# Two output channels per pointwise product, and the rounding of the depthwise sums moved to ScalarE

### What does this kernel compute?

```python
def conv_preact_0(x, d):              # x is _gn(x)
    sim = einsum('bchw,nc->bnhw', x / norm(x), d / norm(d))
    dist = (1.0 - sim) * 0.5
    replace = (min(dist) < 0.625)
    return x * (1 - replace) + d[argmin(dist)] * replace

def conv_preact_1(x, ...):            # x is _gn(x)
    out = conv(sign(x), sign(w_dw), 3x3, groups=512)
    out = batchnorm(out, g1, b1, m1, v1)
    out = conv(sign(out), sign(w_pw), 1x1)
    return batchnorm(out, g2, b2, m2, v2)

x = x + conv_preact_0(_gn(x), negative_dict)
x = x + conv_preact_1(_gn(x), ...)
```

### What does the change do?

Pointwise weights become fp16 and hold two output channels, the sign of one plus 1/1024 of the sign of the other; a product (four matmuls) then gives both. VectorE rounds the first channel out into `whole` (`split_pair`), TensorE subtracts it in PSUM with a matmul by a negative identity (`take_whole_off`), and VectorE adds each channel to X (`add_first`, `add_second`). The rounding of the depthwise lower part goes to ScalarE, as a copy into fp8 with a scale, and its subtraction to TensorE (`take_lower_off`). The norms reach pixels on partitions by four transposes and a reduction on VectorE. The choice of rows is one instruction shorter. X is loaded and stored in halves of a block throughout. Setup prepares the packed weights and the points of rounding; small setup tiles share memory with others.

```diff
-PARTS = [2 if b % NU == NU - 1 else 1 for b in range(NB)]
+PARTS = [2] * NB
...
 def product_step(q, u, m):
 
     if q < NI - 2 or (q < NI - 1 and u < NU - 1):
-        return STEPS * (q + 1) + 9 + 2 * KC * (u + 1) + m // 2 * 2
+        return STEPS * (q + 1) + 9 + 2 * KC * (u + 1) + 2 * m
     if q < NI - 1:
-        return STEPS * NI + 8 + m // 4
-    return STEPS * NI + 9 + KC * (u + 1) + m // 2
+        return STEPS * NI + 8 + m
+    return STEPS * NI + 9 + KC * (u + 1) + m
+
+
+def first_add_step(q, u, m):
+
+    step = product_step(q, u, m)
+    return step + (3 if step < STEPS * NI + 8 and m % 2 == 0 else 1)
...
-        pw = sb("pw", [P, KC, C], FP8)
+        pw = sb("pw", [P, KC, 2, P], FP16)
...
+            pool.tensor_scalar(minus16[:], ident[:], -1.0, None, ALU.mult).then_inc(pool_setup, 1)
+            pool.tensor_scalar(minus_units[:], ident[:], -1.0 / UNIT, None, ALU.mult).then_inc(pool_setup, 1)
...
+            def round_lower(q, i):
+
+                act.wait_ge(dw_ok, q * CS + i + 1)
+                a.activation(lower[:, i % 2], dwp[i % 2][:], ACT.Copy, scale=UNIT,
+                             saturate=False).then_inc(lower_ok, 1)
+
...
+                for q, i in UNITS.get(step - 1, []):
+                    round_lower(q, i)
...
+            v.scalar_tensor_tensor(pw[:].rearrange("p k j c -> p (k j) c"), sign_pairs[:, :, 1], 1.0 / PACK,
+                                   sign_pairs[:, :, 0], ALU.mult, ALU.add)
...
-                v.tensor_copy(n2[:, g % 2], misc[:, 0:NT]).then_inc(norm_used, 1)
+                v.reduce_sum(n2[:, g % 2], misc[:].rearrange("p (t c) -> p t c", t=NT), AX.X).then_inc(norm_used, 1)
...
-                dve.wait_ge(pick, 4 * g + 1)
-                v.scalar_tensor_tensor(taken[:], q_min[:], Q_FACTOR, n2[:, s], ALU.mult,
-                                       ALU.is_lt).then_inc(pick, 1)
-                dve.wait_ge(pick, 4 * g + 2)
-                v.tensor_scalar(kept[:, s], taken[:], -1.0, 1.0, ALU.mult, ALU.add).then_inc(pick, 1)
-                v.scalar_tensor_tensor(row_at[:, s], top_at[:, s, :, 0], 1.0, taken[:], ALU.add,
-                                       ALU.mult).then_inc(pick, 1)
+                dve.wait_ge(pick, 3 * g + 1)
+                v.scalar_tensor_tensor(kept[:, s], q_min[:], Q_FACTOR, n2[:, s], ALU.mult,
+                                       ALU.is_ge).then_inc(pick, 1)
+                dve.wait_ge(pick, 3 * g + 2)
+                v.scalar_tensor_tensor(row_at[:, s], kept[:, s], float(ND), top_at[:, s, :, 0], ALU.mult,
+                                       ALU.max).then_inc(pick, 1)
...
-            def round_lower(q, i):
-
-                dve.wait_ge(dw_ok, q * CS + i + 1)
-                at_least(dve, mid_ok, 2 * (q * CS + i - 1))
-                v.tensor_scalar(lower[:, i % 2], dwp[i % 2][:], ROUND, ROUND, ALU.add,
-                                ALU.subtract).then_inc(lower_ok, 1)
-
-            def take_lower_off(q, i):
-
-                dve.wait_ge(lower_ok, q * CS + i + 1)
-                v.tensor_tensor(dwp[i % 2][:], dwp[i % 2][:], lower[:, i % 2],
-                                ALU.subtract).then_inc(upper_ok, 1)
-
-            def finish(q, u, m):
-
-                n = m % KC
-                dve.wait_ge(pw_ok, 2 * CS * q + 2 * KC * u + m + 1)
-                dve.wait_ge(bias_ok, q * CS + KC * u + n + 1)
-                xv = X[:, q % 2, n, px(u + m // KC * NU)]
-                v.scalar_tensor_tensor(xv, pwp[m % 2][:], bn_i[:, 1, n:n + 1], xv, ALU.mult,
-                                       ALU.add).then_inc(out_ok, 1)
+            def split_pair(q, u, m):
+
+                n, j = q * CS + KC * u + m, m % 2
+                dve.wait_ge(pw_ok, n + 1)
+                at_least(dve, first_ok, n - 1)
+                at_least(dve, rest_ok, n - 1)
+                v.tensor_scalar(whole[:, j], pwp[j][:], round_at[:, j:j + 1], round_at[:, j:j + 1], ALU.add,
+                                ALU.subtract).then_inc(whole_ok, 1)
+
+            def add_first(q, u, m):
+
+                n, k = q * CS + KC * u + m, 2 * (m % 2)
+                dve.wait_ge(whole_ok, n + 1)
+                dve.wait_ge(bias_ok, q * CS + KC * u + k + 1)
+                xv = X[:, q % 2, k, px(u + m // 2 * NU)]
+                v.scalar_tensor_tensor(xv, whole[:, m % 2], bn_i[:, 1, k:k + 1], xv, ALU.mult,
+                                       ALU.add).then_inc(first_ok, 1)
+
+            def add_second(q, u, m):
+
+                n, k = q * CS + KC * u + m, 2 * (m % 2) + 1
+                dve.wait_ge(rest_ok, n + 1)
+                dve.wait_ge(bias_ok, q * CS + KC * u + k + 1)
+                xv = X[:, q % 2, k, px(u + m // 2 * NU)]
+                v.scalar_tensor_tensor(xv, pwp[m % 2][:], bn_packed[:, k:k + 1], xv, ALU.mult,
+                                       ALU.add).then_inc(second_ok, 1)
 
...
-                for q, i in UNITS.get(step - 1, []):
-                    round_lower(q, i)
-                for q, u, m in PRODUCTS.get(step - 1, []):
-                    finish(q, u, m)
-                for q, i in UNITS.get(step - 1, []):
-                    take_lower_off(q, i)
+                for q, u, m in FIRST_ADDS.get(step, []):
+                    if (q, u, m) not in SPLITS.get(step, []):
+                        add_first(q, u, m)
+                for q, u, m in SPLITS.get(step, []):
+                    split_pair(q, u, m)
+                for q, u, m in SECOND_ADDS.get(step, []):
+                    add_second(q, u, m)
...
                 if g < BLOCKS:
                     where(g, t)
+                for q, u, m in FIRST_ADDS.get(step, []):
+                    if (q, u, m) in SPLITS.get(step, []):
+                        add_first(q, u, m)
...
-                    last = t_.matmul(misc[:, t:t + 1], sq_sum[:, g % 2, t * P:(t + 1) * P], ones[:],
-                                     start=True, stop=True)
+                    last = t_.transpose(misc[:, t * P:(t + 1) * P], sq_sum[:, g % 2, t * P:(t + 1) * P],
+                                        ident[:])
...
+            def take_lower_off(q, i):
+                pe.wait_ge(lower_ok, q * CS + i + 1)
+                t_.matmul(dwp[i % 2][:], minus_units[:], lower[:, i % 2], start=False, stop=True,
+                          skip_group_check=True).then_inc(upper_ok, 1)
+
...
             def pointwise(q, u, m):
 
-                n = m % KC
+                n, j = q * CS + KC * u + m, m % 2
                 if m == 0:
                     pe.wait_ge(mid_ok, 2 * (q * CS + KC * (u + 1)))
-                pe.wait_ge(out_ok, 2 * CS * q + 2 * KC * u + m + 1)
+                at_least(pe, second_ok, n - 1)
                 for k in range(KC):
-                    last = t_.matmul(pwp[m % 2][:], pw[:, k, n * P:(n + 1) * P],
-                                     mid[:, u % 2, k, m // KC], start=(k == 0), stop=(k == KC - 1))
+                    last = t_.matmul(pwp[j][:], pw[:, k, j], mid[:, u % 2, k, m // 2], start=(k == 0),
+                                     stop=(k == KC - 1))
                 last.then_inc(pw_ok, 1)
 
+            def take_whole_off(q, u, m):
+                pe.wait_ge(whole_ok, q * CS + KC * u + m + 1)
+                t_.matmul(pwp[m % 2][:], minus16[:], whole[:, m % 2], start=False, stop=True,
+                          skip_group_check=True).then_inc(rest_ok, 1)
+
...
+                for q, i in UNITS.get(step - 1, []):
+                    take_lower_off(q, i)
+                for q, u, m in SPLITS.get(step, []):
+                    take_whole_off(q, u, m)
```

More of the change, by code:

```diff
@@ L63 @@
 BASE = 128.0
+UNIT = 2.0 ** -9
 ROUND = 1.5 * 2 ** 23
+PACK = 1024.0
 CS = NU * KC
-PARTS = [2 if b % NU == NU - 1 else 1 for b in range(NB)]
+PARTS = [2] * NB
 ORDER = [u + h * NU for u in range(NU) for h in range(2)]
@@ L108 @@
 BIASES = by_step((bias_step(q, i), (q, i)) for q in range(NI) for i in range(CS))
-PRODUCTS = by_step((product_step(q, u, m), (q, u, m)) for q in range(NI) for u in range(NU)
-                   for m in range(2 * KC))
+PAIRS = [(q, u, m) for q in range(NI) for u in range(NU) for m in range(KC)]
+PRODUCTS = by_step((product_step(*pair), pair) for pair in PAIRS)
+SPLITS = by_step((product_step(*pair) + 1, pair) for pair in PAIRS)
+FIRST_ADDS = by_step((first_add_step(*pair), pair) for pair in PAIRS)
+SECOND_ADDS = by_step((product_step(*pair) + 2, pair) for pair in PAIRS)
 def stat_step(p, n):
@@ L165, in conv_net @@
         halves = sb("halves", [P, 2, 2, ROWS + 1, W], BF16)
-        lower = sb("lower", [P, 2, BP], BF16)
+        lower = sb("lower", [P, 2, BP], FP8)
+        whole = sb("whole", [P, 2, BP], FP16)
         mid = sb("mid", [P, 2, KC, 2, BP], FP8)
@@ L173, in conv_net @@
         ident16 = sb("ident16", [P, P], BF16)
-        ones = sb("ones", [P, 1], FP32)
+        minus16 = sb("minus16", [P, P], FP16)
+        minus_units = sb("minus_units", [P, P], FP16)
+        ones16 = sb("ones16", [P, 1], FP16)
```

(117 more changed lines are left out.)

### Where does the old version spend its time?

One profiled execution on the slowest core, in us unless ns is written; L12 is line 12 of the kernel. 1 busy time (PEld: TensorE's weight loads), 2 busy tenths in 40 slices (PEclk: granted clock), 3 DMA queues, 4 the chain that ended last, 5 costly groups with the idle time before them and its releaser, 6 DMA issues.

```text
span 2742.4 us, 45760 instructions
## 1 busy us (share of the span) xinstructions
PE 2656.1 (97%) x14192; PEld 1412.1 (51%) x14192; DVE 2472.9 (90%) x5575; ACT 2101.0 (77%) x3270; POOL 2194.0 (80%) x2189
## 2 busy tenths in 40 slices
PE   3989999999999999999999999999999999999989
PEld 1445555555555555555555555555555555555543
DVE  6998999899999999999989999999999989988877
ACT  5777787787878778787777778788787777878765
POOL 2878888788888888888888888887888888888865
PEclk9999999999999999999999999999999999999999
DMA  8344566556656555665665655665665665644334
GB/s 299 97 132 132 202 205 205 198 192 213 214 188 212 200 203 198 221 204 185 215 208 191 227 197 196 205 215 185 215 214 186 210 209 196 206 161 149 122 117 154
DMA packets 244676, 526.29 MB, mean 192 GB/s; under 512 B 22209, under 2 KB 22209, under 8 KB 244418
## 3 DMA queue, kind: packets, MB, share of 16 engines
q1 hardware_dynamic: 201792, 389.07, 39.8%
q0 software_dynamic: 40960, 134.25, 16.5%
q10 hardware_dynamic: 1682, 0.04, 0.0%
HBM read 389.06 MB, written 135.27 MB: 191 GB/s over the span
## 4 chain that ended last, share of the span: by engine, by line
PE 84%; DVE 6%; issue 3%; POOL 3%; DMA 2%; ACT 2%; SPq 0%; ACTq 0%; DVEq 0%; POOLq 0%
PE dwp L945 16%; PE pwp L957 15%; PE sim L901 14%; PE sim L903 14%; PE sim L902 14%; PE back L925 7%; PE misc L887 3%; DMA x_next<-in_x 2%; POOL rows L427 1%; DVE bn L648 1%; PE misc L914 1%; DVE X L773 1%; DVE X L751 1%; POOL g_lo L394 1%; DVE back L743 1%
## 5 line engine op out<-in xcount | busy, mean ns | idle before, releaser
L901 PE MATMUL sim<-dT_hi,g_hi 128*128 128x512 f16 x2048 | 776.1, 379 | 18.5 <-POOL g_lo L394 13.3
L903 PE MATMUL sim<-dT_hi,g_lo 128*128 128x512 f16 x2048 | 776.6, 379 | 0.0
L902 PE MATMUL sim<-dT_lo,g_hi 128*128 128x512 f16 x2048 | 776.5, 379 | 0.0
L516 ACT ACTIVATE sq_ring<-X,aff_q 128x512 f32<-128x512 f32 x512 | 411.9, 805 | 455.0 <-POOL sq_sum L387 455.0
L394 POOL TENSOR_TENSOR g_lo<-g_ring,g_hi 128x512 f16<-128x512 f32 x512 | 594.6, 1161 | 203.8 <-ACT g_hi L511 201.2
L427 POOL DMA_INDIRECT rows<-table,row_at x512 | 494.0, 965 | 254.3 <-DVE row_at L735 119.2
L945 PE MATMUL dwp<-plane,diag 128*128 128x512 bf16 x2304 | 547.3, 382 | 7.7 <-POOL plane L417 6.3
L716 DVE MAX8 tops<-sim 128x8 f32<-128x512 f32 x512 | 354.9, 693 | 149.4 <-PE sim L903 148.8
L957 PE MATMUL pwp<-mid,pw 128*128 128x512 fp8e4 x2048 | 483.8, 379 | 0.4 <-ACT mid L553 0.4
L503 ACT ACTIVATE g_ring<-X,aff_g 128x512 f32<-128x512 f32 x512 | 411.5, 804 | 79.0 <-POOL g_lo L394 77.3
L523 ACT ACTIVATE g_sel<-X,aff 128x512 f32<-128x512 f32 x512 | 411.1, 803 | 20.4 <-DVE back L743 20.0
(11 more groups left out here) (92 smaller groups left out, 3354.3 us busy)
## 6 DMA issues: line engine op xcount, KB each, us to landing
x_next<-in_x SPq DMA_DIRECT2D x448, 256.0 KB, 5.8
X<-in_x SPq DMA_DIRECT2D x96, 1024.0 KB, 6.8
out<-X SPq DMA_DIRECT2D x96, 1024.0 KB, 6.1
X<-in_x SPq DMA_DIRECT2D x64, 512.0 KB, 5.8
out<-X SPq DMA_DIRECT2D x64, 512.0 KB, 3.5
rows<-table,row_at POOLq DMA_INDIRECT x512, 5.6
rows<-in_L_conv_negative_dict SPq DMA_DIRECT2D x1, 1024.0 KB, 6.0
X<-in_L_conv_w_pw SPq DMA_DIRECT2D x1, 1024.0 KB, 8.9
```

Source lines behind the costliest of these rows:

```text
L516: a.activation(sq_ring[:, k % 2], X[:, slot(g), k, block_px(g)], ACT.Square, bias=aff_q[:, slot(g), 1, k:k + 1], scale=aff_q[:, slot(g), 0 ...
L901: t_.matmul(sim[t % 2][:], g_h, dT_hi[:, k], start=(k == 0), stop=False)
L902: t_.matmul(sim[t % 2][:], g_h, dT_lo[:, k], start=False, stop=False)
L903: last = t_.matmul(sim[t % 2][:], g_l, dT_hi[:, k], start=False, stop=(k == KC - 1))
```

### How fast was the old version?

| | |
|---|---|
| time, median of 3 runs | 2745.17 us (2742.18 to 2746.7) |
| profiled execution, its own time | 2744.24 us |
| its span in the trace | 2742.4 us |
| TensorE matmul busy | 2656.1 us (97%), 14192 matmuls |
| VectorE busy | 2472.9 us (90%) |
| ScalarE busy | 2101.0 us (77%) |
| GpSimd busy | 2194.0 us (80%) |
| granted TensorE clock, mean | 0.999 |
| chain that ended last | PE 84%, DVE 6%, issue 3%, POOL 3%, DMA 2%, ACT 2% |

### Faster or slower?

The kernel now needs 0.73% more time.

The changed kernel takes 2762.16 us (median of 4 runs, 2761.78 to 2764.42) against 2745.41 us: a ratio of 1.0073, 95% interval 1.0056 to 1.0089. It is slower by 17 us. The profiled execution has a span of 2760.0 us.

The account below looks back on a forecast made before the run. TensorE was taken to bound the repeating part: 2745 us before, less 145 us saved there, plus 20 us (15 of new stalls, 5 for setup and last image), gave 2,620 us, range 2,588 to 2,680.

Parts of the forecast that it names:

- What TensorE saves: Pointwise runs and norms: two matmuls fewer per pair of steps, 110 us, and transposes for the norms, 45 us; together 155 us.
- That the saving becomes time: In the repeating part, taken as bound by TensorE, some 145 us of TensorE's 155 us saving comes off the time.
- new stalls: Middle stretch: ScalarE's 61.1 us wait for GpSimd's sums of squares is slack that roundings fill, at a loss of 15 us.
- The share of busy time: Over the new span, three engines stand at 85 to 91% busy and wait for each other.
- The rounding's price: ScalarE gains 256 roundings of 0.7 us, estimated from VectorE's 700 ns on the same tile, and reaches 2,280 us busy.
- VectorE and GpSimd: Over the whole kernel, VectorE loses some 120 us and keeps its share near 0.91; GpSimd keeps 2,194 us.
- The ends: Setup (packing the weights) and the last image, with the subtraction between two depthwise products, give back 5 us.
- The rival named beforehand: Wait behind GpSimd stays whole: ScalarE gains 23 us in 340, kernel ends near 2,900 us; chance of slower 0.08.

### Why was the prediction wrong?

**What TensorE saves: right.** The prediction took half of the pointwise matmuls away, put two subtractions in and made transposes of the norms, 0.43 us per pair of steps and 0.35 us per block, or 2 x 0.43 + 0.35 = 1.21 us per block. With half of the gathers left out of the changed kernel TensorE alone paces it, at 19.42 us per block against 20.63 us before: 1.21 us less. That the two agree to the hundredth is luck, since single executions of that kernel differ by 4 us, or 0.03 us per block.

**That the saving becomes time: the step that failed.** The prediction saw ScalarE wait 61.1 us in 340 us for GpSimd's sums of squares, took this for slack that the new roundings would fill, and set 15 us aside for new stalls. The wait was no slack but a link of a closed path. In the changed kernel one turn, read from the chain of waits, is 20.33 us: 8.4 us on ScalarE, from a square to a high part, with a rounding of 0.48 us in it, and 12 us on GpSimd, from the low part over four gathers to the sum that releases the next square. That turn is one block's; the mean period of a block stayed at 20.64 us, so the 1.21 us that TensorE saves per block was spent on waiting; over 120 blocks that is 145 us of stalls in place of 15. The new roundings are not all of it: with them cut to 16 of 512 columns the period is 20.07 us, still 0.65 us above TensorE's own work.

**The main cause, shown.** The repeating part is held for the most part by the closed path through ScalarE and GpSimd. With nothing changed but GpSimd's order, the last sum of a block ahead of the gather, the changed kernel took 2712.7 us for 2762.2 us; the same move in the kernel before gave 2743.0 us, ratio 1.0004 (0.9995 to 1.0014). With ScalarE's rounding cut to 16 of 512 columns the changed kernel took 2700.1 us. With two of four gathers left out it took 2613.6 us. VectorE has the same list of passes in all three, and the time falls all the same, so VectorE alone is not the bound that hides the gain. With the sum moved and the rounding cut, both at once, it took 2681.6 us, 20.00 us per block: the closed path accounts for 0.64 of the 1.21 us in this way, and what holds the kernel at 20.00 us then is a chain with 54% of TensorE and 24% of VectorE, whose deciding wait was not found.

**The share of busy time misled.** The prediction argued from 85 to 91% per engine (its own sums give 84% for GpSimd, 87% for ScalarE and 90% for VectorE), under which three engines seemed to have room. GpSimd is busy for 289 of 340 us and ScalarE for 280 in the changed kernel, but in a part of the turn each waits for the other, and the sum over the path is what counts.

**The rounding's price.** The prediction gave it 0.70 us on ScalarE; it takes 0.58 us. But moving it put it on the path that has no slack: cutting it to 16 columns is worth 0.57 us per block, 20.64 to 20.07.

**VectorE and GpSimd.** The prediction let VectorE fall by 120 us and GpSimd stay. VectorE fell by 6 us (2472.9 to 2467.3), as in the middle stretch the addition of the first channel to X takes 938 ns, the pass that rounds it out 797 ns and the second addition 730 ns on the mean, not 690; GpSimd rose by 51 us (2194.0 to 2244.6), 34 us of it in the same 512 gathers (494.0 to 528.2). The first addition reads two tiles in SBUF, where the addition of the kernel before read one of its two in PSUM, and it and GpSimd delay each other. GpSimd's operations that share time with a first addition take some 58 us more than the medians of their kinds, all its others 2 us, so its rise comes from there. In the turn above one gather of four has 1.28 us for 0.95 us, and it begins during such an addition. How much of the closed path's length comes from it was not isolated by a run; by that gather, or by the gathers' 34 us over 128 blocks, it would be about 0.3 us per block, an estimate.

**The ends.** The prediction gave setup and last image 5 us together. They cost 1.9 and 13.0 us, and this is why the kernel is slower and not merely unchanged. In the last image the period of a unit rose from 3.69 to 4.28 us, since ScalarE rounds a new unit before it takes the signs of the older one, for which the next depthwise product waits: the last depthwise product ends 6.0 us later behind the last norms (96.0 for 90.0 us). With that order turned round and the subtraction put ahead of the product it is 3.26 us, and the kernel took 2752.2 us. The other 7 us stand behind the last depthwise product, where six pointwise products follow one another through two banks, each with three passes of VectorE and a subtraction, the last three with TensorE at half its clock (19.3 us from that product's end to the end of the last addition, 12.3 us before).

**The rival named beforehand.** The prediction priced its slower side at 2,900 us, for a wait behind GpSimd that stays whole. It went part of that way: the wait fell from 61.1 to 50.2 us while ScalarE's work rose by 15 us. The mechanism, a wait that is not slack, was the right one, and its chance of 0.08 was far too small. Its price was too high: it put all roundings of the stretch, 23 us in 340, on top of the period, while one of the two roundings of a block lies in the turn and the turn had been hidden behind TensorE's longer work.

### What carries over to other kernels?

When a kernel's bounding engine gets less to do, look for the next closed path before taking the gain: follow one wait of the other engines round until it comes back to the same instruction, add up the pieces, and compare the turn with the new floor of the bounding engine. A wait of an engine that is not the bound is slack only if the path through it is shorter than the new period. Where two in-order engines hand work to each other, the place of one operation (a sum behind four gathers) has a price of its own, here 0.36 us per block, and work moved onto one of them costs time even where its busy share shows room, here 0.57 us per block. A pass that reads a tile in SBUF where it read PSUM before can lengthen the work of GpSimd beside it.

### What did the runs show of the hardware?

VectorE operations that read two tiles from SBUF wait for an elementwise operation of GpSimd that has begun before them. One of them has four columns. Its source view in the kernel after (duration min, median, max in ns; first and last start in us):

```profile
L740 DVE TENSOR_TENSOR quot<-var,quot x16: 161/1076/1093, 48.7 to 2436.1; 128x4 f32<-128x4 f32 x16
```

In the kernel before its median was 164 ns. The timeline of the kernel after, at one of the 16 places (start us, us, engine, line):

```profile
1277.02 1.16 POOL L425 TENSOR_TENSOR g_lo<-g_ring,g_hi 128x512 f16<-128x512 f32 x1 [0.86 <-ACT g_hi L544]
1277.12 1.07 DVE L740 TENSOR_TENSOR quot<-var,quot 128x4 f32<-128x4 f32 x1
```

GpSimd's operation begins 0.1 us ahead and ends at 1278.18; the four columns end at 1278.19. In the kernel before GpSimd had no such operation running at most of the 16 places; at two where it had, the four columns took 780 and 839 ns. The wait is not confined to two inputs: a multiplication by a constant that reads one tile of 128x4 and writes another, both in SBUF, had a median of 170 ns before and 1000 ns after, beside another operation of GpSimd. The first addition (two SBUF tiles, 128x512) had a median of 734 ns and a maximum of 1647 ns; the second addition, whose other input is in PSUM, stayed within 680 to 752 ns; single gathers rose from at most 1134 to 1478 ns. All 67 of the 256 first additions that took over 800 ns began while an elementwise operation of GpSimd ran. In the other order GpSimd is the one delayed (timeline of the kernel after):

```profile
1361.56 0.73 DVE L823 SCALAR_TENSOR_TENSOR X<-whole,bn_i,X 128x512 f32<-128x512 f16 x1
1361.68 1.75 POOL L448 TENSOR_TENSOR plane<-halves 128x576 bf16<-128x576 bf16 x1 [1.06 <-ACT halves L574]
```

The addition keeps its 0.73 us, and the packing of a plane takes 1.75 us, where its shape had a mean of 1283 ns in the kernel before. The 111 gathers that begin during a first addition take 1300 ns on the mean, for a median of 947 ns of all. The Trainium skill, GPSIMD Engine Reference, section Specifications, says that GpSimd shares its SBUF interfaces with VectorE and that contention comes with VectorE instructions in a two-port mode or with two SBUF inputs. The trace agrees for two SBUF inputs, by the difference between the two additions.

The granted TensorE clock of the changed kernel was 1.00 up to 2742 us and 0.50 from 2745 us on, 0.62 on the mean of the last 20 us. TensorE was busy for 36.5 of the 47 us from 2690 us to the last depthwise product's end at 2737 us and for 4.3 of the next 8 us. Two products of the same four matmuls in that stretch, in the chain (start, us, what):

```profile
2742.16 1.04 PE pwp L1026 x4
...
2748.13 1.90 PE pwp L1026 x4
```

The later one took 1.90 us for 1.04 us, the 1.2 GHz level for the 2.4 GHz one. The last three such groups took 1.84, 1.90 and 1.90 us, 2.5 us more than at 1.04 us each. In the kernel before, which ends on 32 matmuls back to back, the clock stayed at 1.00 over the last 22 us.
